# Attention pooling over 200 keys, eight cores: a PSUM bank lent out later, weight blocks spread, the mask in three loads, fourteen weight columns on ScalarE, two more folded units

## The chip, the cores and the metric

The kernel runs on the 8 cores of one Trainium2 chip. Each core gets 256 of the 2048 batch rows and works alone; nothing is exchanged. The metric is the device time in microseconds (us) of the slowest core.

## What is computed

```python
att_input = concatenate([q, keys, q - keys, q * keys], axis=-1)     # q: the row's query, repeated 200 times
h1 = relu(att_input @ W1 + b1)          # (b, 200, 512) -> 64
h2 = relu(h1 @ W2 + b2)                 # 64 -> 64
scores = (h2 @ W3 + b3)[..., 0]
scores = where(mask == 0, -1e9, scores)
output = softmax(scores) @ keys         # (b, 128)
```

b is 2048 rows, each with 200 keys of 128 numbers, all float32.

## The kernel before, in words

The concatenation is never built. For a batch row the first layer is (W1k - W1q' + q * W1p) applied to the keys plus a term that depends on the query alone, so each batch row has a first-layer weight matrix of its own, 128 x 64: `we[:, r, :]` = w4 * q_t[:, r] + w_key. The query's own term goes into `bias1` (L413).

**Chunks and steps.** A core's 256 rows are 16 chunks of 16 rows. A step t is half a chunk (8 rows), so chunk n is in steps 2n and 2n+1. A step has two places, 2t and 2t+1 (half steps). On TensorE (PE) a step is: `layer1(t, 0)`, `layer1(t, 1)` (L534, 16 matmuls), `layer3(n)` if t = 2n+3 (L573), the broadcasts of place 2t (L590), `layer2(t-1)` (L546), the broadcasts of place 2t+1. Every engine runs its own list strictly in the order in which the code writes it, and semaphores tie the lists together.

**Softmax and the sum.** The scores of chunk n come from `layer3(n)`. VectorE (DVE) masks them with a predicated copy (L679), takes the maximum (L683), ScalarE (ACT) does the exponential (L444), DVE the reciprocal of the sum (L686), and GpSimd (POOL) splits the probabilities into three bf16 parts (`split_parts`, L340 to L351). PE spreads these over all 128 partitions: a unit is two batch rows, 8 units to a chunk, two units to a place, from place 4n+10 on. DVE sums each row of a unit against the keys with one instruction (`sum_rows`, L699). The first unit of each chunk from 4 to 13 (`FOLDED`, ten units) is not summed so: ACT copies it out of PSUM (`fold_copy`, L474), POOL multiplies and folds it (`fold`, L369 to L381), and DVE only adds up the last 50 numbers of each row (`fold_sum`, L707), six places later.

**The PSUM banks.** Scores and units rotate through four banks `ps_b0` to `ps_b3`, the one least recently used first (`bank_plan`). PE waits in `free_bank` until the former use of the bank has been read. Bank 3 also holds, from the start, the two operands with which DVE makes weights (`w_key_ps`, `w4_ps`, L615 to L620); its first other use waits until DVE has made the last weights (L563).

**The weights.** DVE makes the rows 0 to 15 one by one (L625), then the rows 16 to 127 in 14 blocks of 8 rows, a multiply (L632) and an add (L640) each, the multiply of the next block written ahead of the add of this one. Blocks 0 to 7 come before the first softmax; `later = {6: [8], 7: [9, 10], 8: [11], 9: [12, 13]}` puts the rest at places. The rows 128 to 255 are made by POOL, all rows at once for one of the 64 columns of the weight matrix (`weights`, L330): 34 columns before the split of chunk 0, then 8, 8, 7 and 7 before the next four (`SLICES`). They are needed from step 16 on.

**The loads.** SyncE (SP) issues all loads of keys and mask on one queue, in the order of the code. The keys are a ring of 7 chunks; chunks 0 to 2 come in eight pieces. The mask of chunks 0 to 2 is loaded after the sixth piece, that of chunks 3 to 15 in one go after chunk 5 and before chunk 6. `copy_predicated` waits for it at chunks 0 and 3 (L677).

Of the kernel before, what the change touches and what calls it, by code (L numbers as in the profile page):

```python
# [29 lines left out]
RING = 7  # L30
MASK_AFTER, MASK_FIRST = 5, 3
PIECES = [(0, 0, 4), (0, 4, 8), (0, 8, 12), (0, 12, 16), (1, 0, 8), (1, 8, 16), (2, 0, 8), (2, 8, 16)]
# [20 lines left out]
WE_BLOCKS = (WE_ROWS - WE_SINGLE) // WE_BLOCK  # L53
WE_START, W3_AFTER = 8, 3

SLICES = (34, 42, 50, 57, 64)

# [56 lines left out]

FOLDED = [8 * n for n in range(4, 14)]
FOLD, FOLD_LATER = S // 4, 6
# [20 lines left out]
def bank_plan():  # L137


    plan, last = {}, {bank: None for bank in range(BANKS)}  # L140

    def take(use):
        bank = next(iter(last))
        plan[use] = bank, last.pop(bank)
        last[bank] = use

    for t in range(LAST_STEP):
        if t == NSTEP + 1:
            last = {**{BANKS + j: None for j in range(2)}, **last}
        for n in range(NCH):  # L150
            if t == l3_step(n):
                take(("scores", n))
        for k in units_at(t, 0) + units_at(t, 1):
            take(("unit", k))
    return plan
# [5 lines left out]
def build_program():  # L161
# [6 lines left out]
    with ExitStack() as ctx:  # L168
# [50 lines left out]
        params_loaded = sem("params_loaded")  # L219
        mask_loaded = [sem("first_mask_loaded"), sem("rest_mask_loaded")]  # L220
        first_keys = [sem(f"first_keys{i}") for i in range(len(PIECES))]
# [14 lines left out]
        block_product = sem("block_product")  # L236
        we_slice = sem("we_slice")
        l1_done = sem("l1_done")
        relu1_done = sem("relu1_done")
# [25 lines left out]
        def _(sp):  # L265

            def load_mask(part, n0, n1):
                for q in range(QUADS):
                    sp.dma_start(mask_sb[32 * q:32 * q + R4 * PARTS, n0:n1, :],
                                 mask[q * R4 * PARTS:(q + 1) * R4 * PARTS, n0:n1, :]).then_inc(mask_loaded[part], 16)  # L270

            sp.dma_start(par[:, 0:EARLY], params[:, 0:EARLY]).then_inc(early_loaded, 16)
            for i, (n, i0, i1) in enumerate(PIECES):
                sp.dma_start(ring[:, n, i0 * S:i1 * S], keys[n][:, i0 * S:i1 * S]).then_inc(first_keys[i], 16)
                if i == MASK_AFTER:
                    sp.wait_ge(mask_cleared, 1)
                    load_mask(0, 0, MASK_FIRST)
            for n in range(PIECES[-1][0] + 1, NCH):
                if n == RING - 1:
                    load_mask(1, MASK_FIRST, NCH)  # L280
                if n >= RING:
# [16 lines left out]
        def _(pool):  # L298
# [29 lines left out]
            def weights(h0, h1):  # L328
                for h in range(h0, h1):
                    ins = nc.gpsimd.tensor_scalar(we[:, WE_ROWS:, h], q_t[:, WE_ROWS:], w4[:, h:h + 1], w_key[:, h:h + 1],  # L330
                                                  ALU.mult, ALU.add)
                if h1 == H:
                    ins.then_inc(we_slice, 1)
# [55 lines left out]
            for n in range(NCH):  # L389

                upto = SLICES[n] if n < len(SLICES) else H
                if done < upto:
# [14 lines left out]
        def _(act):  # L407
            act.dma_start(par[:, EARLY:], params[:, EARLY:]).then_inc(params_loaded, 16)


            act.wait_ge(params_loaded, 16)
            act.wait_ge(qw_done, 1)
# [65 lines left out]
            for t in range(LAST_STEP + 1):  # L478
# [19 lines left out]
                for k in helped_at(t, 0):  # L498
                    help_sum(k)

        @block.tensor
        def _(pe):
# [10 lines left out]
            def layer1(t, j):  # L513
# [11 lines left out]
                elif 4 * k == WE_ROWS:  # L525
                    pe.wait_ge(we_slice, 1)
                if k >= 2:

                    pe.wait_ge(relu1_done, k - 1)
# [79 lines left out]
        def _(dve):  # L609
# [57 lines left out]

            later = {6: [8], 7: [9, 10], 8: [11], 9: [12, 13]}

            def softmax(n, op):  # L670
# [3 lines left out]
                if op == 0:  # L674
                    dve.wait_ge(l3_done, n + 1)
                    dve.wait_ge(filled, n + 1)
                    if n in (0, MASK_FIRST):  # L677
                        dve.wait_ge(mask_loaded[n > 0], 16 * QUADS)
                    nc.vector.copy_predicated(sc[:, b, :], mask_sb[:, n, :],  # L679
# [84 lines left out]
```

## Time and profile before

| | |
|---|---|
| device time, median of 2 runs | 138.67 us (138.58 to 138.76) |
| the profiled execution: device time | 139.34 us |
| its slowest core (core 3), first to last instruction | 137.8 us |
| the other cores | 132.8 to 136.7 us |
| busy on core 3: PE, DVE, ACT, POOL | 114.6, 121.3, 96.5, 98.6 us |

1.5 us of the device time lie outside the slowest core's span. Busy times add up instructions that partly overlap at their ends, so a DVE without a gap shows some 94% and not 100%.

### The profile page before, as it was taken

The page shows a single profiled execution, that of the slowest core. Times are in us where ns is not written, and L with a number is a line of the kernel's source. Part 1 is how long each engine was busy: PE and PEld are TensorE (multiplying, and loading weights), DVE is VectorE, ACT ScalarE, POOL GpSimd, SP SyncE. Part 2 cuts the span into 40 slices and gives each one's busy share as a digit, 9 for nine tenths or more (in the row PEclk, how much of TensorE's full clock was granted, in tenths as well). Part 3 has the DMA queues.
Part 4 walks back from the last instruction along what each step waited for, and adds up shares of the span by engine and source line. Part 5 has one row for each costly group of instructions (what it writes and reads, how often), then busy time and mean ns, then how long its engine had stood idle before and what let it go on. Part 6 is the DMA issues. An engine that isn't in the chain of part 4 may idle for free.

```text
span 137.8 us, 5639 instructions; the slowest of 8 cores (132.8 to 137.8 us)
## 1 busy us (share of the span) xinstructions
PE 114.6 (83%) x1547; PEld 65.9 (48%) x1547; DVE 121.3 (88%) x567; ACT 96.5 (70%) x256; POOL 98.6 (72%) x204
## 2 busy tenths in 40 slices
PE   4559794899989899999999996899999999865050
PEld 1135453446545565655656652656555556432010
DVE  1599999999998989898999997487999999999984
ACT  0246771847787686888989898278988989864282
POOL 7699999694989596338576775841858585878860
PEclk9977999779999999999999999689999999999655
DMA  3999999999999999968576775836700000000000
GB/s 62 219 288 315 316 355 341 326 355 342 208 136 314 420 321 334 322 215 342 168 318 198 285 264 226 322 153 208 291 2 7 0 5 5 5 0 0 2 5 21
DMA packets 3822, 27.62 MB, mean 200 GB/s; under 512 B 624, under 2 KB 880, under 8 KB 2080
## 3 DMA queue, kind: packets, MB, share of 16 engines
q1 hardware_dynamic: 3648, 27.22, 60.6%
q8 instruction: 14, 0.23, 0.8%
q14 instruction: 16, 0.13, 0.4%
q10 hardware_dynamic: 144, 0.04, 0.1%
HBM read 27.13 MB, written 0.13 MB: 198 GB/s over the span
## 4 chain that ended last, share of the span: by engine, by line
PE 45%; DVE 31%; issue 17%; DMA 3%; DVEq 1%; ACT 1%; ACTq 0%
PE ps L534 21%; DVE junk L699 14%; PE ps L546 10%; PE ps_b L590 8%; DVE we L632 6%; PE ps_b L573 5%; DMA par<-params 3%; DVE w_sb L661 3%; DVE we L625 2%; DVE sc L679 2%; DVE we L640 2%; DVE nmax L683 1%; ACT pr L444 1%; DVEq L698 1%; PE ps L590 0%
## 5 line engine op out<-in xcount | busy, mean ns | idle before, releaser
L699 DVE SCALAR_TENSOR_TENSOR junk<-ring,ps_b 128x200 f32<-128x200 f32 x220 | 80.3, 423 | 3.8 <-PE ps_b L590 3.4
L534 PE MATMUL ps<-ring,we 128*64 128x200 f32 x512 | 54.3, 357 | 4.4 <-DMA ring<-keys 2.5
L425 ACT ACTIVATE h<-ps,bias 128x200 f32<-128x200 f32 x128 | 45.2, 429 | 8.9 <-PE ps L534 8.2
L534 PEld LDWEIGHTS ps<-ring,we 128*64 128x64 f32 x512 | 36.8, 144 | 17.2 <-issue 12.3
L435 ACT ACTIVATE h<-ps,par 128x400 f32<-128x400 f32 x64 | 34.5, 596 | 2.0 <-PE ps L546 1.7
L546 PE MATMUL ps<-h,par 64*64 64x400 f32 x256 | 31.0, 513 | 2.5 <-ACT h L435 2.4
L590 PE MATMUL ps_b<-parts,sel 64*64 64x201 bf16 x492 | 25.0, 263 | 7.7 <-DVE junk L699 4.3
L330 POOL TENSOR_SCALAR we<-par,w_key 128x128 f32<-128x128 f32 x64 | 29.7, 565 | 0.0
L590 PEld LDWEIGHTS ps_b<-parts,sel 64*64 64x64 bf16 x492 | 12.0, 107 | 31.6 <-issue 31.5
L340 POOL TENSOR_SCALAR high<-pr,par 128x201 bf16<-128x201 f32 x16 | 7.0, 437 | 18.7 <-DVE pr L686 18.7
L699 DVE DVE_READ_ACCUMULATOR junk<-ring,ps_b 128x1 f32 x220 | 18.2, 83 | 0.0
L444 ACT ACTIVATE pr<-sc,nmax 128x200 f32<-128x200 f32 x16 | 7.4, 463 | 14.1 <-DVE nmax L683 14.1
L573 PE MATMUL ps_b<-h,w_sb 128*32 128x200 f32 x240 | 13.4, 341 | 0.0
L546 PEld LDWEIGHTS ps<-h,par 64*64 64x64 f32 x256 | 9.7, 135 | 5.0 <-issue 4.7
L351 POOL TENSOR_TENSOR parts<-rest,middle 128x201 bf16<-128x201 f32 x16 | 9.1, 571 | 3.2 <-PE ps_b L590 2.1
L343 POOL TENSOR_TENSOR rest<-pr,high 128x201 f32<-128x201 f32 x16 | 9.1, 570 | 2.4
L369 POOL TENSOR_TENSOR fold_prod<-fold_prob,ring 128x400 f32<-128x400 f32 x10 | 9.6, 963 | 0.0
L632 DVE TENSOR_TENSOR we<-par,ps_b 128x512 f32<-128x512 f32 x14 | 9.4, 678 | 0.0
L640 DVE TENSOR_TENSOR we<-we,ps_b 128x512 f32<-128x512 f32 x14 | 9.4, 678 | 0.0
L573 PEld LDWEIGHTS ps_b<-h,w_sb 128*32 128x32 f32 x240 | 6.3, 110 | 5.9 <-issue 4.6
L345 POOL TENSOR_SCALAR middle<-rest,par 128x201 bf16<-128x201 f32 x16 | 7.0, 437 | 2.8 <-POOL rest L343 2.8
L679 DVE COPY_PREDICATED sc<-mask_sb,ps_b 128x200 f32<-128x200 int32 x15 | 5.7, 383 | 3.4 <-PE ps_b L573 2.1
(43 smaller groups left out, 77.5 us busy)
## 6 DMA issues: line engine op xcount, KB each, us to landing
ring<-keys SPq DMA_DIRECT2D x13, 1600.0 KB, 10.5
ring<-keys SPq DMA_DIRECT2D x4, 800.0 KB, 13.1
ring<-keys SPq DMA_DIRECT2D x4, 400.0 KB, 7.5
mask_sb<-mask SPq DMA_DIRECT2D x4, 121.9 KB
par<-params SPq DMA_DIRECT2D x1, 256.0 KB, 3.8
out<-out_t SPq DMA_DIRECT2D x2, 64.0 KB, 4.0
mask_sb<-mask SPq DMA_DIRECT2D x4, 28.1 KB
par<-params ACTq DMA_DIRECT2D x1, 37.0 KB, 4.0
```

The source lines that it names most:

```text
L330: ins = nc.gpsimd.tensor_scalar(we[:, WE_ROWS:, h], q_t[:, WE_ROWS:], w4[:, h:h + 1], w_key[:, h:h + 1], ALU.mult, ALU.add)
L343: nc.gpsimd.tensor_tensor(rest[:, :], pr[:, b, :], high[:, :], ALU.add).then_inc(split, 1)
L369: nc.gpsimd.tensor_tensor(fold_prod[:, :, :], fold_prob[:, x % 2, :, 0:S], keys_of_unit, ALU.mult).then_inc(fold_multiplied, 1)
L425: ins = nc.scalar.activation(h1[:, t % 2, j, u * S:(u + 1) * S], ps_1[k % 2][:, u * S:(u + 1) * S], ACT.Relu, bias=bias1[:, 2 * k + u:2 * ...
L435: nc.scalar.activation(h2[:, n % 2, t % 2, half, :], ps_2[half][:, 0:QT], ACT.Relu, bias=par[:, B2_AT:B2_AT + 1]).then_inc(relu2_done, 1)
L534: mm = pe.matmul(ps_1[k % 2][half * H:(half + 1) * H, u * S:(u + 1) * S], we[:, r, :], ring[:, n % RING, i * S:(i + 1) * S], start=True, s ...
L546: mm = pe.matmul(ps_2[half][j * H:(j + 1) * H, 0:QT], w2[half * H:(half + 1) * H, :], h1[half * H:(half + 1) * H, t % 2, j, :], start=True ...
L573: mm = pe.matmul(bank[32 * q:32 * (q + 1), 0:S], w3_sb[:, u, :], h2[:, n % 2, q // 2, q % 2, u * S:(u + 1) * S], start=u == 0, stop=u == 1)
L590: mm = pe.matmul(ps_b[BANK["unit", k][0]][half * H:(half + 1) * H, j * SC:(j + 1) * SC], sel[pair, q % 2, 2 * u + j, :], parts[pair, n % 2 ...
L632: nc.vector.tensor_tensor(we[:, r:r + WE_BLOCK, :], q_t[:, r:r + WE_BLOCK].unsqueeze(2).to_broadcast([P, WE_BLOCK, H]), w4_ps.unsqueeze(1) ...
L640: nc.vector.tensor_tensor(we[:, r:r + WE_BLOCK, :], we[:, r:r + WE_BLOCK, :], w_key_ps.unsqueeze(1).to_broadcast([P, WE_BLOCK, H]), ALU.ad ...
L699: nc.vector.scalar_tensor_tensor(out=junk[:, m % JUNK, :], in0=ring[:, n % RING, i * S:(i + 1) * S], scalar=bank[:, j * SC + S:(j + 1) * S ...
```

## The change

Five edits:

1. `bank_plan` starts with three banks; bank 3 joins the rotation at step 6 (place 12) and is the next one taken there. Before, it was in the rotation from the start and was taken at place 10.
2. DVE makes the blocks 8 to 13 one to a place, at places 6 to 11. Before, they were at places 6 to 9. Within a place a block stands behind that place's sums.
3. The mask comes in three loads: chunks 0 to 2 after the fifth piece of keys, chunks 3 to 7 before the keys of chunk 4, chunks 8 to 15 before the keys of chunk 6.
4. Of the 64 columns of the later weights POOL makes 50 (32, 8, 7 and 3) and ACT 14: eight ahead of `bias1`, two at the end of each of its steps 0, 1 and 2.
5. Chunks 2 and 3 are folded too: twelve folded units and not ten.

```diff
-MASK_AFTER, MASK_FIRST = 5, 3
+MASK_AFTER = 4
+MASK_LOADS = [(0, 3), (3, 8), (8, 16)]
+MASK_AT = {1: 4, 2: 6}
+WE_BANK_FREE = 6
+
+POOL_H = 50
+ACT_H = {-1: (50, 58), 0: (58, 60), 1: (60, 62), 2: (62, 64)}
-SLICES = (34, 42, 50, 57, 64)
+SLICES = (32, 40, 47, 50)
-FOLDED = [8 * n for n in range(4, 14)]
+FOLDED = [8 * n for n in range(2, 14)]

 def bank_plan():
-    plan, last = {}, {bank: None for bank in range(BANKS)}
+    plan, last = {}, {bank: None for bank in range(BANKS - 1)}
...
     for t in range(LAST_STEP):
+        if t == WE_BANK_FREE:
+            last = {BANKS - 1: None, **last}

# SyncE
                 if i == MASK_AFTER:
                     sp.wait_ge(mask_cleared, 1)
-                    load_mask(0, 0, MASK_FIRST)
+                    load_mask(0)
             for n in range(PIECES[-1][0] + 1, NCH):
-                if n == RING - 1:
-                    load_mask(1, MASK_FIRST, NCH)
+                for part, at in MASK_AT.items():
+                    if n == at:
+                        load_mask(part)

# ScalarE
+            def columns(h0, h1):
+                for h in range(h0, h1):
+                    ins = nc.scalar.activation(we[:, WE_ROWS:, h], q_t[:, WE_ROWS:], ACT.Identity,
+                                               scale=w4[:, h:h + 1], bias=w_key[:, h:h + 1])
+                if h1 == H:
+                    ins.then_inc(act_slice, 1)
+
+            act.wait_ge(w1_ready, 2)
+            columns(*ACT_H[-1])
             act.wait_ge(params_loaded, 16)
...
+                if t in ACT_H:
+                    columns(*ACT_H[t])

# TensorE, layer1
                 elif 4 * k == WE_ROWS:
                     pe.wait_ge(we_slice, 1)
+                    pe.wait_ge(act_slice, 1)

# VectorE
-            later = {6: [8], 7: [9, 10], 8: [11], 9: [12, 13]}
+            later = {6: [8], 7: [9], 8: [10], 9: [11], 10: [12], 11: [13]}
```

DVE, before, from the last multiply at place 9 to the first sums of place 12. L632 and L640 are multiply and add of a block of weights, L679 is the masked copy of the scores of chunk 1, L699 the sums of a unit (two rows); `ps_b2` and so on is the bank that is read:

```order
L632 TENSOR_TENSOR we<-par,ps_b3 128x512
L640 TENSOR_TENSOR we<-we,ps_b3 128x512 x2
L679 COPY_PREDICATED sc<-mask_sb,ps_b1 128x200
L699 SCALAR_TENSOR_TENSOR junk,out_t<-ring,ps_b2 128x200 x2
L683 TENSOR_REDUCE nmax<-sc 128x1
L699 SCALAR_TENSOR_TENSOR junk,out_t<-ring,ps_b3 128x200 x2
L686 RECIPROCAL pr<-rsum 128x1
L699 SCALAR_TENSOR_TENSOR junk,out_t<-ring,ps_b0 128x200 x2
L699 SCALAR_TENSOR_TENSOR junk,out_t<-ring,ps_b1 128x200 x2
L699 SCALAR_TENSOR_TENSOR junk,out_t<-ring,ps_b2 128x200 x2
```

DVE, changed, the same stretch (L702 is now the masked copy, L722 the sums, L654 and L662 multiply and add):

```order
L654 TENSOR_TENSOR we<-par,ps_b3 128x512
L662 TENSOR_TENSOR we<-we,ps_b3 128x512
L702 COPY_PREDICATED sc<-mask_sb,ps_b1 128x200
L722 SCALAR_TENSOR_TENSOR junk,out_t<-ring,ps_b2 128x200 x2
L706 TENSOR_REDUCE nmax<-sc 128x1
L722 SCALAR_TENSOR_TENSOR junk,out_t<-ring,ps_b0 128x200 x2
L654 TENSOR_TENSOR we<-par,ps_b3 128x512
L662 TENSOR_TENSOR we<-we,ps_b3 128x512
L709 RECIPROCAL pr<-rsum 128x1
L722 SCALAR_TENSOR_TENSOR junk,out_t<-ring,ps_b1 128x200 x2
L722 SCALAR_TENSOR_TENSOR junk,out_t<-ring,ps_b2 128x200 x2
L662 TENSOR_TENSOR we<-we,ps_b3 128x512
```

One multiply and two adds have moved from ahead of the copy to behind it: a multiply and an add behind the sums of place 10, and the last add behind those of place 11. What follows the last row above is the first unit of place 12, which is now read from bank 3.

PE, before, the first layer of step 6 and the broadcast of place 12, with what each waits for:

```order
L534 MATMUL ps_11<-ring,we 64x200 [waits we_rows,relu1_done]
L534 MATMUL ps_11<-ring,we 64x200 x3
L590 MATMUL ps_b2<-parts,sel 64x201 [waits parts_ready,rows_summed]
L590 MATMUL ps_b2<-parts,sel 64x201
L590 MATMUL ps_b3<-parts,sel 64x201 x2
```

PE, changed, the same place:

```order
L556 MATMUL ps_11<-ring,we 64x200 [waits we_rows,relu1_done]
L556 MATMUL ps_11<-ring,we 64x200 x3
L612 MATMUL ps_b3<-parts,sel 64x201 [waits parts_ready,we_rows,rows_summed]
L612 MATMUL ps_b3<-parts,sel 64x201
L612 MATMUL ps_b0<-parts,sel 64x201 x2
```

The order of PE's work is the same. The wait for all weights (`we_rows`), which stood at the broadcast of place 10, now stands at that of place 12.

## Rows read from the trace of the kernel before

**Rows 1.** The page: busy time of each engine, and busy tenths in 40 slices.

```profile
PE 114.6 (83%) x1547; PEld 65.9 (48%) x1547; DVE 121.3 (88%) x567; ACT 96.5 (70%) x256; POOL 98.6 (72%) x204
DVE  1599999999998989898999997487999999999984
```

**Rows 2.** The chain of waits on core 3: start us, us, what; layer 3 of chunks 4 to 6.

```profile
50.47 0.81 PE ps_b L573 x16
...
57.47 0.81 PE ps_b L573 x16
...
63.86 0.81 PE ps_b L573 x16
```

**Rows 3.** Timeline of core 3: start us, us, engine, instruction, [idle before it, releaser].

```profile
14.71 1.57 PE L534 MATMUL ps<-ring,we 128*64 128x200 f32 x16 [0.88 <-DMA ring<-keys]
...
22.53 0.37 DVE L679 COPY_PREDICATED sc<-mask_sb,ps_b 128x200 f32<-128x200 int32 x1
...
26.92 0.68 DVE L632 TENSOR_TENSOR we<-par,ps_b 128x512 f32<-128x512 f32 x1
...
28.11 0.68 DVE L632 TENSOR_TENSOR we<-par,ps_b 128x512 f32<-128x512 f32 x1
28.71 1.27 DVE L640 TENSOR_TENSOR we<-we,ps_b 128x512 f32<-128x512 f32 x2
28.89 1.01 PE L573 MATMUL ps_b<-h,w_sb 128*32 128x200 f32 x16
30.11 0.38 DVE L679 COPY_PREDICATED sc<-mask_sb,ps_b 128x200 f32<-128x200 int32 x1
30.14 0.37 PE L590 MATMUL ps_b<-parts,sel 64*64 64x201 bf16 x8 [0.24 <-DVE we L640]
30.60 0.43 DVE L699 SCALAR_TENSOR_TENSOR junk<-ring,ps_b 128x200 f32<-128x200 f32 x1
```

**Rows 4.** Timeline of core 3, later: PE and the first sum of place 12; the copies of chunks 2 and 3.

```profile
33.06 0.37 PE L590 MATMUL ps_b<-parts,sel 64*64 64x201 bf16 x8
...
33.98 0.42 DVE L699 SCALAR_TENSOR_TENSOR junk<-ring,ps_b 128x200 f32<-128x200 f32 x1
...
37.10 0.39 DVE L679 COPY_PREDICATED sc<-mask_sb,ps_b 128x200 f32<-128x200 int32 x1 [0.25 <-PE ps_b L573]
...
44.35 0.38 DVE L679 COPY_PREDICATED sc<-mask_sb,ps_b 128x200 f32<-128x200 int32 x1 [0.64 <-DMA mask_sb<-mask]
```

**Rows 5.** Timeline of core 5, same columns, around the copy of chunk 1.

```profile
24.75 0.88 PE L573 MATMUL ps_b<-h,w_sb 128*32 128x200 f32 x16
27.22 0.37 DVE L679 COPY_PREDICATED sc<-mask_sb,ps_b 128x200 f32<-128x200 int32 x1
27.45 0.37 PE L590 MATMUL ps_b<-parts,sel 64*64 64x201 bf16 x8 [1.82 <-DVE we L640]
```

**Rows 6.** Groups of instructions of core 3: line, shapes, count | busy, mean ns | idle before.

```profile
L330 POOL TENSOR_SCALAR we<-par,w_key 128x128 f32<-128x128 f32 x64 | 29.7, 565 | 0.0
L340 POOL TENSOR_SCALAR high<-pr,par 128x201 bf16<-128x201 f32 x16 | 7.0, 437 | 18.7 <-DVE pr L686 18.7
L413 ACT ACTIVATE bias<-ps,par 128x128 f32<-128x128 f32 x1 | 0.4, 367 | 0.0
L474 ACT COPY fold_prob<-ps_b 128x402 f32<-128x402 f32 x10 | 4.9, 494 | 3.1 <-PE ps_b L590 3.0
```

**Rows 7.** Timeline of core 3: ACT at the start, and the first mask load on SyncE's queue.

```profile
4.76 2.46 SPq L269 DMA_DIRECT2D mask_sb<-mask  x4
6.10 1.28 ACT L413 ACT_TABLE_LOAD   x1 [6.10 <-PE ps L508]
8.32 0.74 ACT L425 ACTIVATE h<-ps,bias 128x200 f32<-128x200 f32 x2 [0.56 <-PE ps L534]
```

**Rows 8.** Timeline of core 6: PE after its idle time at place 10.

```profile
30.15 0.37 PE L590 MATMUL ps_b<-parts,sel 64*64 64x201 bf16 x8 [1.81 <-DVE we L640]
31.69 2.94 PE L534 MATMUL ps<-ring,we 128*64 128x200 f32 x16
```

More of the change, by code:

```diff
@@ L219, in build_program @@
         params_loaded = sem("params_loaded")
-        mask_loaded = [sem("first_mask_loaded"), sem("rest_mask_loaded")]
+        mask_loaded = [sem(f"mask_loaded{part}") for part in range(len(MASK_LOADS))]
         first_keys = [sem(f"first_keys{i}") for i in range(len(PIECES))]
@@ L237, in build_program @@
         we_slice = sem("we_slice")
+        act_slice = sem("act_slice")
         l1_done = sem("l1_done")
@@ L265, in _, with load_mask @@
         def _(sp):
-            def load_mask(part, n0, n1):
+            def load_mask(part):
+                n0, n1 = MASK_LOADS[part]
                 for q in range(QUADS):
@@ L331, in weights @@
                                                   ALU.mult, ALU.add)
-                if h1 == H:
+                if h1 == POOL_H:
                     ins.then_inc(we_slice, 1)
@@ L389, in _ @@
             for n in range(NCH):
-                upto = SLICES[n] if n < len(SLICES) else H
+                upto = SLICES[n] if n < len(SLICES) else POOL_H
                 if done < upto:
@@ L676, in softmax @@
                     dve.wait_ge(filled, n + 1)
-                    if n in (0, MASK_FIRST):
-                        dve.wait_ge(mask_loaded[n > 0], 16 * QUADS)
+                    for part, (n0, _) in enumerate(MASK_LOADS):
+                        if n == n0:
+                            dve.wait_ge(mask_loaded[part], 16 * QUADS)
                     nc.vector.copy_predicated(sc[:, b, :], mask_sb[:, n, :],
```

## The prediction

> **What bounds the kernel now.** I read the page first. DVE is the busiest engine, 121.3 of 137.8 us, and its slices stand at 8 or 9 tenths from the second to the last but for one dip [rows 1]. The chain of waits shows where it binds. It goes through DVE's weights until 30 us, then through PE at a fixed beat: layer 3 of chunk 4 at 50.47, of chunk 5 at 57.47, of chunk 6 at 63.86 [rows 2]. A chunk so takes 7.00 us without a fold and 6.39 with one. PE's work hardly differs between the two, DVE's does (two sums less), so it is DVE that sets the beat and PE waits for banks. Hence this rule for the rest: a gap or an added instruction in DVE's list after place 10 moves the end by as much, and what another engine gains counts only if DVE had waited for it.
>
> Next I followed the timeline of the slowest core, core 3, from 22 to 45 us. DVE is without a gap in its weights until 29.98 (28.71 + 1.27), copies the scores of chunk 1 at 30.11, and starts the first sum at 30.60 [rows 3]. PE is hardly held up by bank 3 here: 0.24 us at 30.14. Its scores of chunk 1 are ready only at 29.90 (28.89 + 1.01) [rows 3]. Core 5 looks different. Its scores are ready at 25.63 (24.75 + 0.88), DVE comes to the copy at 27.22, and PE has stood 1.82 us for bank 3 [rows 5]. The timelines of all eight cores fall into these two kinds. In four (1 to 4) the scores come within 0.3 us of DVE's last weights, since PE there had a slow stretch before. In four (0, 5, 6, 7) they wait 1.5 us for DVE.
>
> **The change part by part.** *Blocks 12 and 13, one to a place.* A block costs 1.19 us (28.11 less 26.92), an add alone 0.60 (half of the 1.19 of a multiply and add) [rows 3]. One multiply and two adds move behind the copy of chunk 1, 1.8 us together. DVE's total stays. On a core like core 5 the copy comes at about 25.75, 1.47 earlier, as the scores are there. On a core like core 3 it comes at about 30.0, 0.1 earlier: DVE stands idle from 28.2 for scores that are not there, and the 1.8 us follow later.
>
> *Bank 3 from step 6 on.* The broadcast of place 12 takes bank 3 and now waits for block 13, which DVE makes right ahead of the sums that need this broadcast. From the copy of chunk 1 to the first sum of place 12 DVE takes 3.87 us now (33.98 less 30.11) [rows 3, 4]. With 1.8 more, and 0.1 less that it waits for the exponential, block 13 ends 5.57 after the copy. PE starts 0.16 later (30.14 against 29.98), at 5.73, and DVE its sums 0.46 behind that (30.60 less 30.14) [rows 3]. So DVE loses 0.62 us with nothing to cover it, where before the masked copy stood in just such a gap. PE, which had reached place 12 at 33.06, now stands idle for some 2.7 us, so its lead over DVE is gone. From the start of place 12 to the copy of chunk 2 lie 4.04 us now (37.10 less 33.06) with PE at work all through [rows 4]. The distance from the copy of chunk 1 to that of chunk 2 becomes 5.73 + 4.04 = 9.8 us, against 6.99 on core 3 (37.10 less 30.11). That is +2.8, and with the earlier copy +2.7 on a core like core 3; on one like core 5 it is +2.6 over its 7.2, less 1.47, so +1.1.
>
> What it costs beyond that: the clock. Core 6 stood 1.81 us at place 10, and a little later the 16 matmuls of layer 1 took 2.94 us where they take 1.57 on the other cores [rows 3, 8], the low level of 1.2 GHz. Core 7 did the same, cores 0 and 5 did not. An idle stretch of 2.7 us at place 12 can bring this about, for 0 to 1.4 us. I take 0 for the sum and 1.4 for the upper end. The Trainium skill ("TensorE: Matmul & The Clock Gate", Part 1: The HAM clock gate) has throttled as the default state and activity as what releases it; by that rule the new gap would cost about the same 1.4 us, and the trace agrees in two of the four cores that stood at place 10.
>
> *The mask in three loads.* DVE waits 0.64 us for the mask at 44.35 [rows 4]. Without it the copy would still wait for PE's scores, some 0.3 us as at its neighbours; the spacing is 7.25 (44.35 less 37.10) against 6.89 on core 4, which doesn't meet the wait. The gain is 0.36 us here, 0.9 on core 5 (its chunk spacing there is 7.79), and nothing on three of the eight. The mask of chunks 3 to 7 now goes ahead of chunk 4's keys. These are needed some 10 us after they land, which covers it. The first mask load goes ahead of the last piece of chunk 1. Its four issues take 2.46 us of SyncE's list [rows 7], but the queue then holds over 1 MB still to be moved, so the piece comes only some 0.3 to 1 us later. PE waits for these pieces (0.88 us at 14.71) and would be later by that much, which is hidden: DVE comes to the first scores at 22.53, 2.6 us after they are ready [rows 3]. Cost 0; where DVE comes early, as on core 5, up to 1.
>
> *Fourteen columns on ScalarE.* No ACT instruction of this shape exists. The nearest are the 128-element ACTIVATE into a plain row, 367 ns, as one end, and POOL's own column of the same strided write, 565 ns, as the other [rows 6]. I take 367, since it is the same engine. Eight of them are 2.9 us. ACT comes to them at about 5.4 and not 6.1, as it needs no matmul, loads its table (1.28), and would have `bias1` at about 10.0; the first relu, at 8.32 now [rows 7], moves to 10.1, by 1.8 us. PE stands for keys in this stretch, so the loss is eaten up by 14.71; the six later columns fall into ACT's idle time there. POOL's column is dearer than its 201-element row of 437 ns [rows 6]. The Trainium skill ("SBUF — State Buffer", Door 1) says that each access that crosses to a new 16-byte line pays a penalty; these writes are 256 bytes apart. By that rule ACT's column would come out at the upper end, 4.5 us for eight, and the first relu at 11.7. The 2.6 us ahead of 22.53 would still cover what is left of it. Cost taken: 0, upper end 1.5. POOL ends its first slice one microsecond earlier, but on core 3 it waits for the reciprocal anyway (18.7 us of such waits in all [rows 6]). Gain 0.
>
> *Folds of chunks 2 and 3.* Each makes a chunk 7.00 - 6.39 = 0.61 us shorter [rows 2]. ACT's copy (494 ns [rows 6]) and POOL's fold find room: POOL is rid of 14 columns, 6.6 us by its pace, and has three of them left (1.4 us) in the chunk in which it folds first. Gain 1.2 for both. If POOL were late, the copy of the next fold would be, at worst costing the 1.2 again.
>
> **The sum.** On core 3: +2.7 (bank 3 and blocks) - 0.36 (mask) - 1.2 (folds) = +1.1 us. On a core like core 5: +1.1 - 0.9 or less - 1.2 = -1.0 to -0.1. The slowest core decides, and of the cores the first kind is the more likely to be it. Its own device time is 139.34, so the sum gives 140.4; the median of the runs is 0.67 lower. I weigh the two kinds a little (the slowest core is not always of the first) and take +0.9 on the median: 138.67 + 0.9 = 139.6 us.
>
> **The rivals.**
>
> *R1, the clean gain.* PE's loss at place 12 is taken back because PE, not DVE, has slack later, and the gains stand: 1.2 for the folds, 0.4 to 0.9 for the mask, 1.5 for the earlier start of the units on half the cores. For it: PE does stand 1.8 us at place 10 on four cores. Against it: 1.8 us of weights are only moved, and the beat of DVE has no slack to give. It would give 138.67 - 1.2 - 0.6 = 136.9, down to 135.9 with half of the earlier start.
>
> *R2, the wait at place 12 and a slow clock behind it.* The idle PE falls to the low level, and layer 1 and the broadcasts of step 6 and 7 run at half speed on the critical core: +1.4 on the forecast's +1.1 on the slowest core, and with the price of an ACT column at its upper end up to 1.5 more. It decides where PE's idle time ahead of place 12 is over 2 us on a core of the first kind. For it: six of twelve idle stretches of 1.8 to 2.7 us between 20 and 32 us were followed by a slow stretch, by the granted clock of the eight cores. Time: 138.67 + 2.5 = 141.2, with 142.5 as its end.
>
> *R3, the ACT columns decide the start.* They delay the relus so that scores 0 come after 22.5 on most cores. Price at most 4.5 + 1.5 less the slack of 2.6 and the wait for keys, about 1.5 on the forecast: 141.1.
>
> **How the numbers follow.** Forecast 0.46, R1 0.24, R2 0.22, R3 0.08. The range runs from 136.9 (R1) to 141.9 (inside R2). A measurement tells about 2% from no change, 2.8 us, so faster means under 135.9 and slower over 141.4. Only the far end of R1 is under 135.9: 0.07. Half of R2 and a third of R3 are over 141.4: 0.13. Same: 0.80.
>
> **What would show each step.** The copy of chunk 1 1.5 us earlier on some cores and not earlier on others. PE idle for over 2 us at place 12 for DVE's add of weights, DVE idle 0.5 to 0.7 us right behind it, and 9 to 10 us from copy 1 to copy 2. No wait for the mask at chunk 3. A chunk beat of 6.4 us from chunk 2's units on. ACT's column near 367 ns, the first relu near 10 us, the first copy unmoved at 22.5. The forecast is wrong if the later copies (from chunk 6 on) are at or ahead of where they are now on cores of the first kind, or if the beat after chunk 4 isn't the same in both.

## The result and the profile after

The changed kernel is slower by half a per cent: its median is 139.43 us, that of the kernel before 138.51 us in the same sessions, and the ratio is 1.0057 with a 95% interval from 1.0034 to 1.0081. That is 0.8 us. The ratio is taken over the executions outside the slower state that a program on all 8 cores sometimes runs in, so it is not quite the quotient of the two medians, and two of the profiled executions were in that state, those of the kernel before and of the changed kernel with bank plan and blocks of before.

The page of the changed kernel, the engine row and DVE's slices, to be read against [rows 1]:

```profile
PE 114.9 (84%) x1547; PEld 65.8 (48%) x1547; DVE 120.2 (88%) x561; ACT 102.4 (75%) x272; POOL 97.1 (71%) x198
DVE  1599999999749898989899999789997999999984
```

DVE's busy time on the slowest core fell by 1.1 us, which is about what the two folds take off it. The profiled execution itself took 138.74 us, 0.6 less than the 139.34 of the kernel before: these two single executions do not show the 0.8 us, the many timed ones do. What they show is where DVE now stands: slices 10 and 11, from 34.3 to 41.2 us, are at 7 and 4 tenths where they were at 9. The place shows in the timeline of core 5 of the changed kernel (start us, us, engine, instruction, idle before it and its releaser), which answers to [rows 5] and [rows 4]. L595 is layer 3, L702 the masked copy, L662 a block's add, L612 a broadcast, L722 a sum:

```profile
25.14 0.89 PE L595 MATMUL ps_b<-h,w_sb 128*32 128x200 f32 x16
...
26.23 0.39 DVE L702 COPY_PREDICATED sc<-mask_sb,ps_b 128x200 f32<-128x200 int32 x1 [0.33 <-PE ps_b L595]
...
28.71 1.57 PE L556 MATMUL ps<-ring,we 128*64 128x200 f32 x16 [0.91 <-DMA ring<-keys]
...
30.82 0.68 DVE L662 TENSOR_TENSOR we<-we,ps_b 128x512 f32<-128x512 f32 x1
...
31.86 0.37 PE L612 MATMUL ps_b<-parts,sel 64*64 64x201 bf16 x8 [1.58 <-DVE we L662]
...
32.40 0.43 DVE L722 SCALAR_TENSOR_TENSOR junk<-ring,ps_b 128x200 f32<-128x200 f32 x1 [0.90 <-PE ps_b L612]
```

```profile
35.81 0.38 DVE L702 COPY_PREDICATED sc<-mask_sb,ps_b 128x200 f32<-128x200 int32 x1 [0.53 <-PE ps_b L595]
```

The rows show a loop. DVE ends block 13 at 31.50, PE has stood 1.58 us for it, starts place 12 at 31.86, and DVE stands 0.90 us for that; on six other cores it is 0.90 as well, and 2.09 on core 1. From the copy of chunk 1 to that of chunk 2 lie 9.58 us (35.81 less 26.23). PE met something new as well: at 28.71 it waited for the keys of chunk 3, since it had come to step 6 earlier than before. Core 5 is the fastest of this execution; on core 0, the slowest, PE stood longer and the layer 1 behind it was slow:

```profile
34.40 0.37 PE L612 MATMUL ps_b<-parts,sel 64*64 64x201 bf16 x8 [2.52 <-DVE we L662]
...
36.41 2.54 PE L556 MATMUL ps<-ring,we 128*64 128x200 f32 x16
```

The next table has the start of DVE's masked copies, as a mean over the eight cores of each profiled execution (from the eight timelines), us. The differences are called beats here:

```
                          copy 0  copy 1  copy 2  copy 3 |  0-1    1-2    2-3    3-4    4-5
before                     21.95   29.41   36.85   44.11 |  7.45   7.45   7.25   6.95   7.00
changed                    20.83   26.85   36.84   44.57 |  6.02  10.00   7.73   6.56   6.49
bank and blocks alone      21.83   28.25   39.14   46.04 |  6.42  10.89   6.90   6.88   7.04
folds alone                20.76   28.32   35.95   43.67 |  7.57   7.63   7.72   7.00   6.51
mask alone                 21.71   29.22   36.86   43.77 |  7.51   7.64   6.90   6.94   7.41
columns alone              21.68   29.11   36.75   44.15 |  7.44   7.64   7.40   7.18   7.25
changed, bank and blocks
 of before                 21.48   28.90   36.58   43.56 |  7.42   7.67   6.98   6.97   7.59
changed, old blocks        21.42   28.84   37.04   44.19 |  7.43   8.19   7.15   6.77   6.51
changed, bank 3 last       21.79   28.40   37.79   44.83 |  6.61   9.38   7.04   6.79   6.52
changed, blocks by 10      21.69   27.90   36.44   43.69 |  6.22   8.54   7.24   6.98   7.30
changed, old folds         21.60   27.83   38.21   45.28 |  6.23  10.38   7.07   6.88   7.26
```

One execution each stands behind a row, so a single beat can be off by some tenths; the beat from copy 1 to copy 2 stands far outside that. By cores it takes two values. In the changed kernel it is 9.57 to 9.72 us on six cores, and 11.21 and 10.76 on cores 0 and 1, where the 16 matmuls of layer 1 took 2.54 and 2.81 us instead of 1.57. With bank and blocks alone it is 9.58 on core 6, the only one without a slow layer 1, and 10.8 to 11.4 on the others.

### The profile page after: what moved, and what is told of

Its sections match the earlier page's. It is cut to its first block, busy times and chain, and to the rows that moved or that the text cites. A ratio compares the mean times of both kernels' runs of the same rounds, so it can differ in the third digit from the quotient of the medians.

```text
span 137.2 us, 5662 instructions; the slowest of 8 cores (132.3 to 137.2 us)
## 1 busy us (share of the span) xinstructions
PE 114.9 (84%) x1547; PEld 65.8 (48%) x1547; DVE 120.2 (88%) x561; ACT 102.4 (75%) x272; POOL 97.1 (71%) x198
## 4 chain that ended last, share of the span: by engine, by line
PE 56%; DVE 25%; issue 12%; DMA 3%; DVEq 1%; ACT 1%; ACTq 0%
PE ps L556 25%; PE ps L568 13%; DVE junk L722 11%; PE ps_b L612 10%; PE ps_b L595 7%; DVE we L654 4%; DMA par<-params 3%; DVE w_sb L683 3%; DVE we L647 2%; DVE sc L702 1%; DVE we L662 1%; DVE nmax L706 1%; ACT pr L463 0%; ACT h L454 0%; DVEq L721 0%
## 5 line engine op out<-in xcount | busy, mean ns | idle before, releaser
L722 DVE SCALAR_TENSOR_TENSOR junk<-ring,ps_b 128x200 f32<-128x200 f32 x216 | 78.9, 423 | 2.5 <-PE ps_b L612 2.3
L612 PE MATMUL ps_b<-parts,sel 64*64 64x201 bf16 x492 | 24.9, 263 | 9.0 <-DVE junk L722 4.8
L612 PEld LDWEIGHTS ps_b<-parts,sel 64*64 64x64 bf16 x492 | 11.9, 107 | 32.6 <-issue 32.5
L340 POOL TENSOR_SCALAR we<-par,w_key 128x128 f32<-128x128 f32 x50 | 23.4, 571 | 0.0
L722 DVE DVE_READ_ACCUMULATOR junk<-ring,ps_b 128x1 f32 x216 | 17.9, 83 | 0.0
L595 PE MATMUL ps_b<-h,w_sb 128*32 128x200 f32 x240 | 13.3, 338 | 0.1
L379 POOL TENSOR_TENSOR fold_prod<-fold_prob,ring 128x400 f32<-128x400 f32 x12 | 11.6, 967 | 0.0
L702 DVE COPY_PREDICATED sc<-mask_sb,ps_b 128x200 f32<-128x200 int32 x15 | 5.7, 383 | 4.8 <-PE ps_b L595 4.1
L662 DVE TENSOR_TENSOR we<-we,ps_b 128x512 f32<-128x512 f32 x14 | 9.5, 680 | 0.0
L654 DVE TENSOR_TENSOR we<-par,ps_b 128x512 f32<-128x512 f32 x14 | 9.4, 679 | 0.0
L595 PEld LDWEIGHTS ps_b<-h,w_sb 128*32 128x32 f32 x240 | 6.4, 109 | 5.6 <-issue 4.5
L493 ACT COPY fold_prob<-ps_b 128x402 f32<-128x402 f32 x12 | 5.9, 495 | 4.1 <-PE ps_b L612 4.1
```

Source lines behind the costliest of these rows:

```text
L379: nc.gpsimd.tensor_tensor(fold_prod[:, :, :], fold_prob[:, x % 2, :, 0:S], keys_of_unit, ALU.mult).then_inc(fold_multiplied, 1)
L595: mm = pe.matmul(bank[32 * q:32 * (q + 1), 0:S], w3_sb[:, u, :], h2[:, n % 2, q // 2, q % 2, u * S:(u + 1) * S], start=u == 0, stop=u == 1)
L612: mm = pe.matmul(ps_b[BANK["unit", k][0]][half * H:(half + 1) * H, j * SC:(j + 1) * SC], sel[pair, q % 2, 2 * u + j, :], parts[pair, n % 2 ...
L654: nc.vector.tensor_tensor(we[:, r:r + WE_BLOCK, :], q_t[:, r:r + WE_BLOCK].unsqueeze(2).to_broadcast([P, WE_BLOCK, H]), w4_ps.unsqueeze(1) ...
L662: nc.vector.tensor_tensor(we[:, r:r + WE_BLOCK, :], we[:, r:r + WE_BLOCK, :], w_key_ps.unsqueeze(1).to_broadcast([P, WE_BLOCK, H]), ALU.ad ...
L722: nc.vector.scalar_tensor_tensor(out=junk[:, m % JUNK, :], in0=ring[:, n % RING, i * S:(i + 1) * S], scalar=bank[:, j * SC + S:(j + 1) * S ...
```

## The experiments

All ratios are against the kernel before, timed in five rounds. Diffs are against the kernel before where a heading says "alone", else against the changed kernel.

### The bank plan with the blocks, alone

```diff
-    plan, last = {}, {bank: None for bank in range(BANKS)}
+    plan, last = {}, {bank: None for bank in range(BANKS - 1)}
+        if t == WE_BANK_FREE:
+            last = {BANKS - 1: None, **last}
-            later = {6: [8], 7: [9, 10], 8: [11], 9: [12, 13]}
+            later = {6: [8], 7: [9], 8: [10], 9: [11], 10: [12], 11: [13]}
```

> The kernel before with only the bank plan and the blocks changed (bank 3 from step 6, blocks 8 to 13 one to a place). Theory (place 12 waits for DVE's block 13, nothing takes it back): slower by 2.0 us or more, 1.4 to 2.5%; copy of chunk 1 to copy of chunk 2 at 9.6 to 11.2 us instead of 7.2, DVE idle 0.9 us right behind block 13, the beat of later chunks unchanged. Rival R1 (the earlier start of the units counts, PE's slack takes the rest back): at least 0.5% faster. On the w3 copies of DVE (L661 before), 3.8 to 4.5 us on 7 of 8 cores before and 1.6 to 1.9 on 7 of 8 after: if they hang on bank or blocks, short here.

Ratio 1.0087 (1.0042 to 1.0131): 1.2 us slower, less than the 2.0 us (1.4%) that was expected at least, and the clean gain (R1) is out. The beat and DVE's idle time came as expected; the w3 copies (four small copies of W3 that DVE makes at about 12 us) were long on seven of eight cores, as in the profile before, so they do not hang on bank or blocks. PE's row at place 12 on core 1, and the stretch behind it, as the timeline and the windows have them (windows: busy us of PE, PEld, DVE, ACT, POOL with counts; then the granted clock, DMA share, GB/s):

```profile
33.61 0.55 PE L593 MATMUL ps_b<-parts,sel 64*64 64x201 bf16 x8 [2.51 <-DVE we L643]
...
35.83 1.95 PE L537 MATMUL ps<-ring,we 128*64 128x200 f32 x16
```

```profile
34.33 0.43 DVE L702 SCALAR_TENSOR_TENSOR junk<-ring,ps_b 128x200 f32<-128x200 f32 x1 [1.08 <-PE ps_b L593]
```

```profile
34.00:36.00 2.00, 2.00 (x22) 0.99 (x19) 1.48 (x8) 0.36 (x1) 2.00 (x5) 0.50 0.97 291
36.00:38.00 2.00, 2.00 (x24) 1.36 (x28) 1.48 (x8) 1.45 (x5) 1.99 (x5) 0.84 1.11 180
```

PE stood 2.5 us for block 13 on all eight cores. Behind it the granted clock was 0.50 on core 1, the 1.2 GHz level, and the 16 matmuls of layer 1 took 0.4 to 1.1 us longer than 1.57 on seven of eight. Core 6 stood just as long and kept 1.00. So the rival R2 is part of the truth on nearly every core. The beat from copy 1 to copy 2 was 10.89 against 7.45, +3.4; copy 1 came 1.2 earlier, so copy 2 came 2.3 later. The wait for the mask at chunk 3 was gone on every core although the mask was loaded as before: the copy now came after the mask. The profile of the kernel before has this wait on two cores, 3 and 5.

### The folds alone

```diff
-FOLDED = [8 * n for n in range(4, 14)]
+FOLDED = [8 * n for n in range(2, 14)]
```

> The kernel before with the folds of chunks 2 and 3 alone. Theory: 1.2 us faster (0.9%), beat of these two chunks 6.4 to 6.5 us instead of 6.9 to 7.1. Rival: POOL, which still has 7 columns of weights ahead of the splits of chunks 3 and 4, is late and the gain is under 0.4%. w3 copies long, as before.

Ratio 0.9990 (0.9954 to 1.0026): the theory missed, the rival holds. The timeline of core 3 shows POOL behind. After the new fold it still had seven columns of weights ahead of the split of chunk 4, and PE waited for that split. It did so on three cores of eight, 1.0 to 1.3 us:

```profile
51.60 3.31 POOL L330 TENSOR_SCALAR we<-par,w_key 128x128 f32<-128x128 f32 x7
54.79 0.44 POOL L340 TENSOR_SCALAR high<-pr,par 128x201 bf16<-128x201 f32 x1
```

```profile
57.96 0.37 PE L590 MATMUL ps_b<-parts,sel 64*64 64x201 bf16 x8 [1.01 <-POOL parts L351]
```

On five cores DVE also waited 1.2 to 1.9 us for the mask at chunk 3. That POOL's lateness is what took the gain was only argued here; the run with folds and columns, further down, speaks against it as the whole cause.

### The mask in three loads, alone

```diff
-MASK_AFTER, MASK_FIRST = 5, 3
+MASK_AFTER = 4
+MASK_LOADS = [(0, 3), (3, 8), (8, 16)]
+MASK_AT = {1: 4, 2: 6}
```

> The kernel before with the mask in three loads alone. Theory: 0 to 0.4% faster, no wait of the masked copy of chunk 3 for the mask on any core. Rival: the keys pieces that come later than before delay the first scores, 0 to 0.7% slower. On the w3 copies: the 4 issues of the first mask load are over earlier; if the copies hang on them, short here.

Ratio 0.9946 (0.9910 to 0.9982), a little more than the theory's end: 0.7 us faster. No core waited for the mask, and the beat from copy 2 to copy 3 went from 7.25 to 6.90. That beat accounts for 0.35 us of the 0.7; where the rest comes from is not shown.

### Fourteen columns on ScalarE, alone

```diff
+ACT_H = {-1: (50, 58), 0: (58, 60), 1: (60, 62), 2: (62, 64)}
-SLICES = (34, 42, 50, 57, 64)
+SLICES = (32, 40, 47, 50)
```

> The kernel before with fourteen columns on ScalarE alone. Theory A (ACT's columns, 0.42 us apart, delay the first relus but that is covered): 0 within 0.3%. Theory B (they or the displaced POOL instructions change how DVE's w3 copies meet POOL's columns): w3 copies under 2 us on most cores, the masked copy of chunk 0 at 20 to 21 us instead of 22.3, and 0.5 to 1.2% faster. Rival: 0.5% slower or more as scores of chunk 0 come late.

Ratio 1.0011 (0.9977 to 1.0045): theory A. Theory B fell: the w3 copies were under 2 us on two cores of eight only. The timeline of ACT on core 0:

```profile
6.22 3.31 ACT L416 ACTIVATE we<-par,w_key 128x128 f32<-128x128 f32 x8
9.33 0.33 ACT L425 ACTIVATE bias<-ps,par 128x128 f32<-128x128 f32 x1
9.81 1.41 ACT L437 ACTIVATE h<-ps,bias 128x200 f32<-128x200 f32 x4
```

The first relu of this core is 1.8 us later than the 8.05 that it has in the profile before, as the prediction had it, and the ratio shows no loss from it.

### The changed kernel with bank plan and blocks of before

```diff
-    plan, last = {}, {bank: None for bank in range(BANKS - 1)}
+    plan, last = {}, {bank: None for bank in range(BANKS)}
-        if t == WE_BANK_FREE:
-            last = {BANKS - 1: None, **last}
-            later = {6: [8], 7: [9], 8: [10], 9: [11], 10: [12], 11: [13]}
+            later = {6: [8], 7: [9, 10], 8: [11], 9: [12, 13]}
```

> The changed kernel with bank plan and blocks of before (folds, mask and columns stay). Theory (the wait at place 12 costs 1.2 us and more, and the folds are worth 1.2 us once POOL is rid of its columns): 1.8 us faster than before (1.3%), all chunk beats from chunk 3 on 6.35 to 6.5 us. Rival (folds, mask and columns together give no more than the mask alone did): 0.5% faster.

Ratio 0.9878 (0.9833 to 0.9924), from six executions: the time came as the theory had it, and the rival (no more than the mask alone) is out. The beats did not come: 6.97 and 7.59 from copy 3 to copy 5 in the mean, where 6.35 to 6.5 was expected. They were 6.35 and 6.38 on cores 0 and 3 from copy 3 to 4 and 6.51 on core 5 from 4 to 5, while on seven cores PE stood 0.5 to 1.9 us for its own queue in this stretch. Bank plan and blocks so cost the changed kernel 1.8%, 2.5 us, twice what they cost alone. One reason is likely: the mask's gain can't be had beside the bank change, as the first experiment had no mask wait left to remove. The difference of the two pairs, 0.9%, has an uncertainty of 0.7%, so more should not be read into it.

### Which half of it: three ways to part block 13 from place 12

Blocks at the old places, bank 3 still from step 6:

```diff
-            later = {6: [8], 7: [9], 8: [10], 9: [11], 10: [12], 11: [13]}
+            later = {6: [8], 7: [9, 10], 8: [11], 9: [12, 13]}
```

> The changed kernel with the blocks of weights at the old places 6 to 9; bank 3 still joins at step 6. Theory (the cost is the last block standing right ahead of the broadcast that needs its bank): no wait of PE for weights at place 12, 1.3 to 1.6% faster than before. Rival (three banks at places 10 and 11 are the cost): about as fast as the changed kernel, 0.3 to 0.8% slower than before.

Ratio 0.9926 (0.9890 to 0.9962). The wait for weights at place 12 is gone, and 1.3% of the changed kernel's time with it. Expected was 1.3 to 1.6% under the kernel before, and it is 0.7% under it, so that part of the theory missed; the rival, that three banks are the whole cost, is out too. What is left against 0.9878 (0.5%, with an uncertainty of 0.6%) may be what three banks cost up to step 6. A stall of that kind shows: PE waits at place 11 for a bank that DVE still has to read, 1.8 us on every core (core 0):

```profile
30.70 0.57 PE L612 MATMUL ps_b<-parts,sel 64*64 64x201 bf16 x8 [1.81 <-DVE junk L722]
```

Bank 3 taken last and not first at step 6, so unit 7 gets it and not unit 4:

```diff
-            last = {BANKS - 1: None, **last}
+            last = {**last, BANKS - 1: None}
```

> The changed kernel, bank 3 joining at step 6 as the last and not the first to be taken, so place 13 (unit 7) gets it. The wait for the weights moves from place 12 to 13. Theory: PE starts place 12 some 1.3 us sooner, DVE's gap behind block 13 goes, copy 1 to copy 2 in 8.6 to 9.2 us; 1.0 to 2.0 us faster than the changed kernel, 0.3 to 0.9% faster than before. Rival (moving 1.8 us of blocks behind the copy is itself the cost): within 0.3% of the changed kernel.

Ratio 0.9942 (0.9906 to 0.9978), as expected. The timeline of core 1 around block 13's add:

```profile
34.14 0.37 PE L612 MATMUL ps_b<-parts,sel 64*64 64x201 bf16 x8 [1.00 <-DVE junk L722]
```

```profile
34.60 0.68 DVE L662 TENSOR_TENSOR we<-we,ps_b 128x512 f32<-128x512 f32 x1
35.20 0.42 DVE L722 SCALAR_TENSOR_TENSOR junk<-ring,ps_b 128x200 f32<-128x200 f32 x1
```

PE broadcasts place 12 before the add, and DVE goes from the add to the sum without a gap, 8.31 us from copy to copy on this core and on three more. The mean of 9.38 is above the 8.6 to 9.2 expected: the other four cores waited 1.5 to 2.9 us for the keys of chunk 3, and three of them had a slow layer 1 behind it. All blocks of weights that were moved behind the copy are still behind it.

Block 13 one place earlier:

```diff
-            later = {6: [8], 7: [9], 8: [10], 9: [11], 10: [12], 11: [13]}
+            later = {6: [8], 7: [9], 8: [10], 9: [11], 10: [12, 13]}
```

> The changed kernel with block 13 at place 10, right behind block 12, so that the sums of place 11 stand between it and place 12. Theory: PE starts place 12 without DVE's gap, as in the kernel with bank 3 last: 1.0 to 2.0 us faster than the changed kernel. Rival: as for that one.

Ratio 0.9945 (0.9911 to 0.9979). The same from the other side. PE still waits for block 13 on four cores (core 3 here), but DVE has the sums of place 11 to do meanwhile and comes to the first sum of place 12 without a gap:

```profile
32.89 0.37 PE L612 MATMUL ps_b<-parts,sel 64*64 64x201 bf16 x8 [1.06 <-DVE we L662]
```

```profile
33.90 0.42 DVE L722 SCALAR_TENSOR_TENSOR junk<-ring,ps_b 128x200 f32<-128x200 f32 x1
```

The beat from copy 1 to copy 2 is 8.3 us on seven cores, against 9.6 to 9.7 in the changed kernel where the clock is not low. Either of the two edits takes 1.1% (1.6 us, with an uncertainty of 0.4%) off the changed kernel. Both stay 0.6 to 0.7% above the 0.9878 of the old bank plan and blocks, with an uncertainty of 0.6%: the moved blocks and the three banks may still cost that, and no run parts the two.

### The w3 copies on GpSimd, on the best kernel so far

```diff
+            pool.wait_ge(neg_ready, 1)
+            for u in range(2):
+                for j in range(2):
+                    if u or j:
+                        pool.wait_ge(w3_ready, 2 * u + j)
+                    nc.gpsimd.tensor_copy(w3_sb[j * H:(j + 1) * H, u, 2 * u + j:2 * u + j + R4 * (PARTS - 1) + 1:R4],
+                                                par[j * H:(j + 1) * H, W3_AT:W3_AT + 1].to_broadcast([H, PARTS])).then_inc(w3_ready, 1)
-                    pe.wait_ge(w3_ready, 1)
+                    pe.wait_ge(w3_ready, 4)
-                    ins = nc.vector.tensor_copy(w3_sb[j * H:(j + 1) * H, u, 2 * u + j:2 * u + j + R4 * (PARTS - 1) + 1:R4],
```

The diff is against the changed kernel with bank plan and blocks of before.

> The kernel without the bank change (folds, mask and columns in, 0.988 of before) with the four w3 copies taken from VectorE and done by GpSimd ahead of its columns. Theory (a DVE copy stands while GpSimd runs its columns, 0.45 us each and on about half of the cores once 2.5 us or more): the masked copy of chunk 0 at 20 to 21 us on every core, no core at 22; 1.0 to 2.0 us faster than without this edit, 2 to 2.7% faster than before. Rival (GpSimd's first split, later by the copies, takes it back, or the slowest core is set elsewhere): 0.986 to 0.992 of before.

Ratio 0.9905 (0.9869 to 0.9941); the rival holds. Half of the theory is right: on GpSimd the four copies take 184 ns each, and copy 0 comes at 20.0 to 21.2 us on every core. But DVE then stands for PE's first scores (core 3):

```profile
21.10 0.40 DVE L701 COPY_PREDICATED sc<-mask_sb,ps_b 128x200 f32<-128x200 int32 x1 [2.45 <-PE ps_b L602]
```

Against the kernel without this edit (0.9878) there is no difference that these runs can tell.

### Folds with columns, and bank and blocks with the mask

Both put parts of the change together on the kernel before. Folds and columns, with the main lines of the edit (the columns themselves as in the experiment on them alone):

```diff
-FOLDED = [8 * n for n in range(4, 14)]
+FOLDED = [8 * n for n in range(2, 14)]
-SLICES = (34, 42, 50, 57, 64)
+POOL_H = 50
+ACT_H = {-1: (50, 58), 0: (58, 60), 1: (60, 62), 2: (62, 64)}
+SLICES = (32, 40, 47, 50)
```

> The kernel before with the folds of chunks 2 and 3 and the fourteen columns on ScalarE. Theory (the folds alone gave nothing since GpSimd came late with its columns at chunk 4): 0.7 to 1.0% faster, chunk beats 3 to 4 and 4 to 5 of 6.4 to 6.7 us and 5 to 6 of 6.35. Rival (folds are worth nothing on the chip): within 0.3% of before.

Ratio 1.0014 (0.9957 to 1.0070). The theory missed in the time. In the trace the beats 3 to 4 and 4 to 5 were 6.39 and 6.51 on two cores (1 and 4), but 6.97 and 6.62 in the mean, since PE stood for its own queue in several, as on core 3:

```profile
47.06 0.28 PE L605 MATMUL ps_b<-parts,sel 64*64 64x201 bf16 x3 [1.30 <-issue]
```

Bank, blocks and mask:

```diff
-MASK_AFTER, MASK_FIRST = 5, 3
+MASK_AFTER = 4
+MASK_LOADS = [(0, 3), (3, 8), (8, 16)]
+MASK_AT = {1: 4, 2: 6}
-    plan, last = {}, {bank: None for bank in range(BANKS)}
+    plan, last = {}, {bank: None for bank in range(BANKS - 1)}
+        if t == WE_BANK_FREE:
+            last = {BANKS - 1: None, **last}
-            later = {6: [8], 7: [9, 10], 8: [11], 9: [12, 13]}
+            later = {6: [8], 7: [9], 8: [10], 9: [11], 10: [12], 11: [13]}
```

> Bank plan, blocks and the mask in three loads. Bank and blocks alone were 0.9% slower, the mask alone 0.5% faster. Theory (with the bank change the copy of chunk 3 comes after the mask has landed anyway): 0.7 to 1.1% slower, the mask's gain is gone. Rival (gains add up): 0.2 to 0.5% slower.

Inconclusive: the six executions lie between 138.07 and 143.91 us and gave no ratio, so the time decides neither for the theory nor for the rival. In the profile no core waited for the mask, and the beat from copy 1 to copy 2 was 10.36 us.

### The changed kernel with the old folds

```diff
-FOLDED = [8 * n for n in range(2, 14)]
+FOLDED = [8 * n for n in range(4, 14)]
```

> The changed kernel with the ten folds of before (bank, blocks, mask and columns as changed). It asks once more what the folds of chunks 2 and 3 are worth, since folds with columns alone gave nothing in the times though the beats of their two chunks were shorter on the cores without a stall. Theory (1.2 us, as predicted): 1.3 to 1.6% slower than before, against 0.57% for the changed kernel; chunk beats 3 to 4 and 4 to 5 at 6.9 to 7.0 us where the changed kernel has 6.35 to 6.65. Rival (stalls of PE's queue eat most of it): 0.5 to 0.9% slower than before.

Ratio 1.0100 (1.0053 to 1.0147), against 1.0057 of the changed kernel. That is just outside of what the theory had (1.3 to 1.6%) and what the rival had (0.5 to 0.9%), and nearer to the rival. The folds are worth 0.4% here, with an uncertainty of 0.5%. The beats 3 to 4 and 4 to 5 went to 6.88 and 7.26, so a fold does shorten the beat, as predicted, by 0.3 to 0.8 us; in the device time less than the 1.2 us of both comes through.

## Why the prediction held, and where its steps missed

The forecast was 139.6 us, 0.7% over the 138.67 shown. Measured was 0.57% over, and the range held. The mechanism that it named first, the wait of PE and DVE for each other at place 12, is the one that the runs show. That the time came within 0.2 us is in part luck: several terms of its sum were off and made up for each other.

**The bank and the blocks.** Predicted: block 13 ends 5.57 us after the copy, place 12 starts at 5.73, the first sum 0.46 behind it, the next copy 4.04 behind place 12, 9.8 us in all. On core 5 it was 5.27, 5.63, 0.54, 3.95 and 9.58. DVE's own stand was forecast at 0.62 us and was 0.90: PE starts 0.36 us behind the add and not 0.16. PE's idle time was forecast at 2.7 and came to 2.5 where it did not wait for keys first (bank and blocks alone). Shown by removal: two one-line edits that part block 13 from place 12 bring back 1.1%, and the beat goes from 9.58 to 8.31 us on a core without a low clock.

**The clock.** Taken as 0 in the sum, 1.4 as the upper end. That was mis-sized. With bank and blocks alone seven of eight cores paid 0.4 to 1.1 us in layer 1 of step 7. The Trainium skill ("TensorE: Matmul & The Clock Gate", Part 1: The HAM clock gate) has activity as what releases the throttle. The trace agrees: 0.50 behind PE's 2.5 us of standing, 0.84 in the next two microseconds with PE at work. The low clock should have been in the sum: the beat from copy 1 to copy 2 was 1.2 to 1.9 us longer on those seven cores than on core 6 (10.8 to 11.4 against 9.58). In the changed kernel itself PE's stand at place 12 was shorter, as it had waited for keys before, and a slow stretch of more than 0.3 us came on three cores only: on core 0 behind place 12 (1.0 us longer), on core 1 behind its wait for keys (1.2), and on core 2 at step 8 behind a wait for ACT (1.2).

**The copy of chunk 1.** Predicted 0.1 us earlier on half of the cores and 1.47 on the others. Measured in the changed kernel: 2.6 earlier in the mean. 1.1 of this came with copy 0 already. The step that failed there is "the first copy unmoved at 22.5": the change does not touch DVE's weights ahead of it, but they take a different time from run to run. The four w3 copies (L661) took 1.6 to 2.0 us together or 3.3 to 4.7, the first kind on one core of eight in the profile before and on seven in that of the changed kernel. Over the thirteen profiles that have them on DVE it is 45 of 104, from one to seven in a profile and with no part of the change that goes with it. So this part of the early copies is luck, and a comparison of the two profiles alone would have credited the change with 1.1 us. The other 1.4 us are the moved blocks, and they came on all eight cores: the split into two kinds failed too. It rested on a slow stretch of PE at 26 us on cores 1 to 4, and no core of the changed kernel's profile had one there; in that of bank and blocks alone copy 1 came late on cores 0 and 4.

**The keys.** Not foreseen: when everything up to step 6 comes earlier, PE meets the keys of chunk 3, which land at 28.7 to 30.5 us. On six cores it waited 0.7 to 2.2 us. On five of them this cost nothing more, as it would have stood for block 13 instead: the beat is 9.57 to 9.72 with or without it. On core 1 a slow layer 1 followed, and place 12 came 1.0 us later behind copy 1 than on core 5.

**The mask.** 0.36 us predicted on the slowest core, 0.7 us measured alone. That it would be worth this in the sum beside the bank change was wrong by these profiles: the bank change by itself moved the copy behind the mask's landing on all cores. Two terms of the sum were not independent.

**The columns.** The sum's 0 is right (1.0011, within 0.3%). The duration of one was mis-sized: 367 ns was taken, and the group of core 0 of the changed kernel shows 600, beyond the 565 that had been kept as the upper end:

```profile
L423 ACT ACTIVATE we<-par,w_key 128x128 f32<-128x128 f32 x14 | 6.3, 600 | 0.0
```

The Trainium skill's rule ("SBUF — State Buffer", Door 1), that accesses which cross to new 16-byte lines pay a penalty, agrees with 600 ns against 367 for the same number of elements in a plain row. But instructions overlap at their ends, and eight columns took 3.31 us, nearer to the 2.9 of the sum than to the 4.5 of the upper end. The cover named in the prediction held.

**The folds.** 1.2 us predicted for both. Alone they gave 0.1% (uncertainty 0.4%). The prediction had room on GpSimd as the condition, which the columns meet, but with the columns they gave no more (1.0014, uncertainty 0.6%). Within the changed kernel they gave 0.4% (0.5%), and with the columns on top of the mask 0.7% (0.6%, 0.9878 against 0.9946). So the term of 1.2 us, 0.9%, was too large or needs something else besides. The beat of a chunk was the right place to read a fold's worth, but a good part of it seems to be lost on the way to the slowest core.

**The slowest core.** The forecast sorted the cores of one execution into two kinds and weighed them. In the changed kernel's profile the slowest is core 0, the only one with long w3 copies, and not one of the kind that was named. Which core is late changes from run to run. The 0.8 us came out near the forecast by terms that cancelled: a slow clock of 1.0 to 1.2 us on some cores, which the sum had left out, and gains of mask and folds that did not come in full, against blocks that moved copy 1 earlier on every core and not on half of them.

**A sign of being wrong that did show.** The prediction called itself wrong if the copies from chunk 6 on were at or ahead of where they were, on cores 1 to 4. On core 1 the copy of chunk 6 went from 64.41 to 63.74 us and on core 3 from 64.88 to 62.64; on cores 2 and 4 it went from 63.77 to 64.75 and from 64.45 to 64.58. Copy 0 had come 1.6 to 2.3 us earlier on these four. That covers the lead of core 1 (0.67) and most of that of core 3 (2.24), but it leaves the sign undecided by two single executions: it took the start for fixed. Its other half, another beat after chunk 4's, did not show: from copy 6 to copy 7 it is 6.34 us in both.

What stays open: why a w3 copy stands for 2 us and more on some cores and for 0.45 on others, how the folds' 1.2 us of DVE's time become 0.4%, and what the moved blocks and the three banks cost by themselves. The cause of PE's waits for its own queue, 1 to 1.9 us in single places on one to six cores of a profile, was not tried.

## What to carry to other kernels

When a resource is freed by the last instruction of one engine, look at what stands right behind this instruction on that engine: if it needs the first thing that is put into the freed resource, both engines stand once for each other, and handing the resource to a later user in the same round, or ending its use one slot earlier, costs a line and gives most of it back (here 1.1% of 1.8%). Not making the change gave more still: the best kernel here left bank plan and blocks as they were and kept mask, folds and columns, 1.2% faster than before. Before two gains are added, ask whether the first moves the point at which the second is earned, and take a start that differs by 1 to 3 us between cores and runs out of a comparison of two profiles.

## What the runs showed of the hardware

A DVE copy of 64x3 floats from SBUF to SBUF took some 440 ns while GpSimd made its columns, one every 0.46 us. On 59 of 104 cores one of the four copies stood far longer, mostly for 2.0, 2.5, 2.9 or 3.4 us, which are 0.45 us apart, as the columns are. The same four copies on GpSimd took 184 ns each. The Trainium skill ("SBUF — State Buffer", SBUF: two separate sides) describes a port pair that DVE and GpSimd lock against each other, each for a whole instruction. The 440 ns agree with one column waited out each time, and the steps of the long ones with whole columns, four to seven of them; that it is this lock was not tried.

The low level of TensorE's clock came behind 2.5 us of standing on seven of eight cores (bank and blocks alone), and behind the 1.8 us at place 10 on 20 of 44 cores in the profiles that have this wait. It cost 0.4 to 1.4 us each time in the 16 matmuls of one layer 1.
